# A perceiver layer on one core: the first loads, the norm of x and the rotation tables in another order

## What was changed

x and the identity are issued behind unit 11 instead of unit 16. The norm of x stands on DVE behind the split of unit 14, and the root on ScalarE behind the cast of unit 15. DVE fills one block of `pt_hi` with zeros at the very start, and TensorE runs eight matmuls on it, into a bank of `ps` that nothing else uses yet, before its first product. That first product is written in the order high by high, rest of Wk by high, high by rest of ctx, each with a wait of its own. The tables `cosk` and `sink` are loaded behind Wq and the tables of Q, ahead of the masks. On TensorE the transposes of the normed x come ahead of the seeds, the three chunks of V between them and Q move behind Q (five chunks before the transposes of Q, three after). On DVE `xt_lo` comes ahead of the rotations, and the rotation of Q ahead of both of K; `k_lo` of each half follows its own rotation, `q_lo` stands between. On ScalarE `xt_hi` comes two casts earlier, and the two `k_hi` come behind the copy of V's left half and `q_hi`, ahead of the copy of V's right half.

```diff
-X_AFTER = 16
+X_AFTER = 11
+NORM_AFTER, ROOT_AFTER = 14, 15
+WARM = 8
...
@@ sync @@
                 if n == X_AFTER:
                     sp.dma_start(soft[:, 0:D], x).then_inc(x_in, 16)
                     sp.dma_start(ident[:, :], ident_d).then_inc(x_in, 16)
-            sp.dma_start(cosk[:, :], cos_k).then_inc(tab_in, 16)
-            sp.dma_start(sink[:, :], sin_k).then_inc(tab_in, 16)
             for i in range(W_U):
                 load_pro(FIRST_W + i, wq_u[0, i])
             sp.dma_start(cosq[:, :], cos_q).then_inc(qtab_in, 16)
             sp.dma_start(sinq[:, :], sin_q).then_inc(qtab_in, 16)
+            sp.dma_start(cosk[:, :], cos_k).then_inc(tab_in, 16)
+            sp.dma_start(sink[:, :], sin_k).then_inc(tab_in, 16)
             load_mask(0)
@@ tensor @@
+            pe.wait_ge(warm_set, 1)
+            for i in range(WARM):
+                nc.tensor.matmul(blk(ps, 0), pt_hi[:, 0:P], blk(pt_hi, 0), start=True, stop=True)
+            first = (blk(wk_hi, 0, P), blk(wk_lo, 0, P), blk(ctx_hi, 0), blk(ctx_lo, 0))
+            pe.wait_ge(unit_hi, 2)
+            nc.tensor.matmul(blk(pk, 0), first[0], first[2], start=True, stop=False)
+            pe.wait_ge(unit_lo, 1)
+            nc.tensor.matmul(blk(pk, 0), first[1], first[2], start=False, stop=False)
+            pe.wait_ge(unit_lo, 2)
+            nc.tensor.matmul(blk(pk, 0), first[0], first[3], start=False, stop=False)
             for c in range(CH):
-                k_project(0, 0, chunks=(c,), ctx_at=lambda c: first_unit("ctx", c), again=False)
+                if c > 0:
+                    k_project(0, 0, chunks=(c,), ctx_at=lambda c: first_unit("ctx", c), again=False)
                 v_project(0, 0, first_unit("wv", c // 4) + 1, chunks=(c,), again=False)
...
             pe.wait_ge(x_in, 32)
-            for n in range(2):
-                mm = nc.tensor.matmul(blk(py, n), ident[:, :], blk(soft, n), start=True, stop=False)
-            mm.then_inc(seeded, 1)
             pe.wait_ge(ln_out, 1)
             for n in range(2):
                 for c in range(4):
                     mm = nc.tensor.transpose(ps[:, n * UW + c * P:n * UW + (c + 1) * P],
                                              soft[:, D + n * UW + c * P:D + n * UW + (c + 1) * P], ident[:, :])
                 mm.then_inc(xt_ps, 1)
-            v_project(0, 1, chunks=range(0, 3), again=False)
+            for n in range(2):
+                mm = nc.tensor.matmul(blk(py, n), ident[:, :], blk(soft, n), start=True, stop=False)
+            mm.then_inc(seeded, 1)
             pe.wait_ge(xt_l, 2)
             q_project(0, lambda j: Unit(FIRST_W + j), again=False)
-            v_project(0, 1, chunks=range(3, 7), again=False)
+            v_project(0, 1, chunks=range(0, 5), again=False)
             q_transposes(0, again=False)
-            v_project(0, 1, chunks=range(7, CH), again=False)
+            v_project(0, 1, chunks=range(5, CH), again=False)
             v_transposes(0, 0)
@@ scalar @@
             for n, kind, j in PROLOGUE:
                 unit(Unit(n), blk({"wk": wk_hi, "wv": wv_hi, "ctx": ctx_hi}[kind], j))
-            root(1)
-            for j in range(4):
+                if n == ROOT_AFTER:
+                    root(1)
+            for j in range(2):
                 unit(Unit(FIRST_W + j), blk(w_hi, j))
-            for n in range(2):
-                act.wait_ge(xt_ps, n + 1)
-                nc.scalar.copy(blk(xt_hi, n), blk(ps, n)).then_inc(xt_h, 1)
-            for j in range(4, W_U):
+            for h in range(2):
+                act.wait_ge(xt_ps, h + 1)
+                nc.scalar.copy(blk(xt_hi, h), blk(ps, h)).then_inc(xt_h, 1)
+            for j in range(2, W_U):
                 unit(Unit(FIRST_W + j), blk(w_hi, j))
-            k_his(0, again=False)
             act.wait_ge(seeded, 1)
-            act.wait_ge(ln_out, 1)
             vt_copy(0, 0)
             q_his_0(0, again=False)
+            k_hi_part(0, 0, again=False)
+            k_hi_part(0, 1, again=False)
             vt_copy(0, 1)
@@ vector @@
+            nc.vector.memset(blk(pt_hi, 0).bitcast(F32), 0.0).then_inc(warm_set, 1)
             nc.vector.memset(ones[:, :], 1.0).then_inc(ones_set, 1)
             for n, kind, j in PROLOGUE:
                 unit(Unit(n), *{"wk": (wk_hi, wk_lo), "wv": (wv_hi, wv_lo), "ctx": (ctx_hi, ctx_lo)}[kind], j)
-            dve.wait_ge(x_in, 32)
-            layer_norm(soft[:, 0:D], soft[:, D:2 * D], 1, 1)
+                if n == NORM_AFTER:
+                    dve.wait_ge(x_in, 32)
+                    layer_norm(soft[:, 0:D], soft[:, D:2 * D], 1, 1)
             for j in range(2):
                 unit(Unit(FIRST_W + j), w_hi, w_lo, j)
+            for h in range(2):
+                lo(blk(xt_lo, h), blk(ps, h), blk(xt_hi, h), xt_l, (xt_h, h + 1))
+            for j in range(2, W_U):
+                unit(Unit(FIRST_W + j), w_hi, w_lo, j)
+            dve.wait_ge(qtab_in, 32)
+            rotate_q(0)
             dve.wait_ge(tab_in, 32)
             rotate(0, 0, again=False)
-            for n in range(2):
-                lo(blk(xt_lo, n), blk(ps, n), blk(xt_hi, n), xt_l, (xt_h, n + 1))
-            for j in range(2, W_U):
-                unit(Unit(FIRST_W + j), w_hi, w_lo, j)
+            k_lo_part(0, 0)
+            q_lo_0(0)
             rotate(0, 1)
-            dve.wait_ge(qtab_in, 32)
-            rotate_q(0)
-            k_los(0)
-            q_lo_0(0)
+            k_lo_part(0, 1)
```

More of the change, by code:

```diff
@@ L182, in perceiver_kernel @@
         unit_hi, unit_lo = sem("unit_hi"), sem("unit_lo")
-        ones_set = sem("ones_set")
+        ones_set, warm_set = sem("ones_set"), sem("warm_set")
         ln_bn, ln_ag, ln_var, ln_rstd, ln_out = (sem(n) for n in ("ln_bn", "ln_ag", "ln_var", "ln_rstd", "ln_out"))
@@ L453, in last_out_project @@
                         mm.then_inc((x1_left, x1_all)[n], 1)
+            pe.wait_ge(warm_set, 1)
[8 more added lines that the diff above has]
+            nc.tensor.matmul(blk(pk, 0), first[0], first[3], start=False, stop=False)
             for c in range(CH):
-                k_project(0, 0, chunks=(c,), ctx_at=lambda c: first_unit("ctx", c), again=False)
+                if c > 0:
+                    k_project(0, 0, chunks=(c,), ctx_at=lambda c: first_unit("ctx", c), again=False)
                 v_project(0, 0, first_unit("wv", c // 4) + 1, chunks=(c,), again=False)
-            k_project(0, 1, ctx_at=lambda c: first_unit("ctx", CH + c), again=False)
+            second_half = lambda c: first_unit("ctx", CH + c)
+            k_project(0, 1, ctx_at=second_half, again=False)
             pe.wait_ge(x_in, 32)
-            for n in range(2):
-                mm = nc.tensor.matmul(blk(py, n), ident[:, :], blk(soft, n), start=True, stop=False)
-            mm.then_inc(seeded, 1)
             pe.wait_ge(ln_out, 1)
@@ L614, in root, with k_hi_part, k_his @@
                 nc.scalar.activation(c["rec"], c["log"], ACT.Exp, scale=-0.5).then_inc(ln_exp, 1)
-            def k_his(m, again=True):
+            def k_hi_part(m, b, again=True):
+                act.wait_ge(k_rot, KB * m + b + 1)
+                if again:
+                    act.wait_ge(scored, 4 * m)
+                nc.scalar.copy(blk(k_hi, b), blk(krot, b)).then_inc(k_h, 1)
+            def k_his(m):
                 for b in range(KB):
[L618 to L621, removed]
+                    k_hi_part(m, b)
             def vt_copy(m, b):
@@ L847, in rotate, with k_lo_part @@
                 nc.vector.tensor_tensor(blk(krot, b), blk(krot, b), kswap[:, :], ALU.add).then_inc(k_rot, 1)
+            def k_lo_part(m, b):
+                lo(blk(k_lo, b), blk(krot, b), blk(k_hi, b), k_l, (k_h, KB * m + b + 1))
             def k_los(m):
                 for b in range(KB):
-                    lo(blk(k_lo, b), blk(krot, b), blk(k_hi, b), k_l, (k_h, KB * m + b + 1))
+                    k_lo_part(m, b)
             def v_los(m):
```

## What the kernel has to compute

```
x = x + attention(layernorm(x), ctx, ctx, mask, wq, wk, wv, wo)
x = x + autocorrelation(layernorm(x))
x = x + lora_experts(layernorm(x), A, B, Wr)

attention:  q = rope(query @ wq)            32 heads of 128
            k = rope(key @ wk)               8 heads of 128
            v = value @ wv                   8 heads of 128
            softmax(q @ k.T / sqrt(128) + mask) @ v, then @ wo
```

## Baseline

| | |
|---|---|
| median of 3 runs | 609.62 us (608.45 to 609.72) |
| the profiled execution | 608.23 us |
| its span, first to last instruction | 606.4 us |
| mean granted TensorE clock in it | 0.998 |
| TensorE busy | 592.1 us, 98% |
| DVE busy | 422.4 us, 70% |
| ScalarE busy | 276.6 us, 46% |

### Its profile

The page is one execution under the profiler, slowest core; times in us unless marked ns, Lnnn a source line. Parts: engine busy times, 40 slices in busy tenths (PEclk is TensorE's granted clock), DMA queues, the critical chain, the costliest instruction groups (busy, mean ns, idle before and its releaser), DMA issues.

```text
span 606.4 us, 9149 instructions
## 1 busy us (share of the span) xinstructions
PE 592.1 (98%) x2990; PEld 495.1 (82%) x2991; DVE 422.4 (70%) x886; ACT 276.6 (46%) x517; POOL 0.2 (0%) x4
## 2 busy tenths in 40 slices
PE   6989999999999999999999999999999999999996
PEld 5678888888888888888888888888888888888773
DVE  6798669393965939478795848578484857848665
ACT  6536253352724426263755426263342626334444
POOL 0000000000000000000000000000000000000000
PEclk9999999999999999999999999999999999999999
DMA  8855114051320515024471515113151421312520
GB/s 280 316 160 176 53 49 159 0 173 35 115 92 5 168 35 173 35 74 136 139 209 36 173 36 152 56 53 120 35 173 35 143 65 47 126 35 70 208 71 35
DMA packets 34401, 64.41 MB, mean 106 GB/s; under 512 B 3984, under 2 KB 4368, under 8 KB 34256
## 3 DMA queue, kind: packets, MB, share of 16 engines
q1 hardware_dynamic: 34384, 64.20, 32.9%
HBM read 63.66 MB, written 0.52 MB: 106 GB/s over the span
## 4 chain that ended last, share of the span: by engine, by line
PE 89%; DVE 5%; DMA 3%; issue 1%; ACT 1%; SPq 0%; DVEq 0%; ACTq 0%
PE pa L323 9%; PE pa L321 9%; PE pa L322 9%; PE pk L323 8%; PE pk L322 8%; PE pk L321 8%; PE ps L321 7%; PE ps L323 7%; PE ps L322 7%; PE pa L406 4%; PE py L321 2%; PE py L323 2%; PE py L322 2%; PE pa L356 2%; DMA raw<-ctx_u_dram 2%
## 5 line engine op out<-in xcount | busy, mean ns | idle before, releaser
L321 PE MATMUL pk<-ctx_hi,wk_lo 128*128 128x512 f32 x256 | 103.1, 403 | 5.3 <-DVE ctx_lo L804 5.3
L891 DVE CUSTOM_DVE_ANT_0 soft<-ps,maskt 128x512 f32<-128x512 f32 x64 | 43.7, 686 | 83.2 <-PE pa L356 72.9
L321 PE MATMUL pa<-ctx_hi,wv_lo 128*128 128x512 f32 x256 | 101.0, 395 | 0.0
L323 PE MATMUL pk<-ctx_hi,wk_hi 128*128 128x512 f32 x256 | 100.5, 392 | 0.0
L322 PE MATMUL pk<-ctx_lo,wk_hi 128*128 128x512 f32 x256 | 100.4, 392 | 0.0
L322 PE MATMUL pa<-ctx_lo,wv_hi 128*128 128x512 f32 x256 | 100.2, 392 | 0.0
L323 PE MATMUL pa<-ctx_hi,wv_hi 128*128 128x512 f32 x256 | 100.1, 391 | 0.0
L804 DVE TENSOR_TENSOR w_lo<-raw,w_hi 128x512 fp32r<-128x512 f32 x128 | 79.8, 682 | 0.2
L606 ACT CAST w_hi<-raw 128x512 fp32r<-128x512 f32 x128 | 72.8, 621 | 6.4 <-DMA raw<-wq_u_dram 3.3
L626 ACT COPY soft<-pa 128x512 f32<-128x512 f32 x32 | 18.7, 584 | 121.7 <-PE pa L323 121.6
L321 PEld LDWEIGHTS pk<-ctx_hi,wk_lo 128*128 128x128 f32 x256 | 48.4, 189 | 14.8 <-DVE ctx_lo L804 5.3
(11 more groups left out here) (148 smaller groups left out, 973.5 us busy)
## 6 DMA issues: line engine op xcount, KB each, us to landing
raw<-wkv_u_dram SPq DMA_DIRECT2D x64, 256.0 KB, 3.6
raw<-wq_u_dram SPq DMA_DIRECT2D x64, 256.0 KB, 3.5
raw<-wo_u_dram SPq DMA_DIRECT2D x64, 256.0 KB, 3.5
raw<-ctx_u_dram SPq DMA_DIRECT2D x32, 256.0 KB, 3.9
maskt<-mask_dram SPq DMA_DIRECT2D x4, 256.0 KB, 5.5
q<-tab_f_dram SPq DMA_DIRECT2D x1, 1024.0 KB, 4.8
inverse<-tab_i_dram SPq DMA_DIRECT2D x1, 514.0 KB, 5.7
soft<-x_dram SPq DMA_DIRECT2D x1, 512.0 KB, 4.1
```

The costliest lines, as they stand in the source:

```text
L321: nc.tensor.matmul(acc, st_lo, mv_hi, start=first, stop=False)
L323: return nc.tensor.matmul(acc, st_hi, mv_hi, start=False, stop=last)
L891: nc.vector.tensor_tensor_reduce(out=blk(soft, i), in0=blk(ps, i % 2), in1=blk(maskt, i % 2), scale=1.0, scalar=LOWEST, op0=ALU.add, op1=A ...
```

## Expected

TensorE bounds the kernel (89% of the chain), while loads and other engines set the pace inside the head. Schedule +2.4 and clock +1.8 make +4.2 us, on the median 609.62 giving 613.8 us, range 610.4 to 616.6.

## On the chip

The edit cost 0.93% of the run time.

The changed kernel takes 614.74 us (median of 6 runs, 613.09 to 617.19) against 609.59 us for the kernel before: ratio 1.0093, 95% interval 1.0069 to 1.0117. The change makes it slower, by 5.2 us between the medians and 5.7 us by the ratio (the ratio's interval is 4.2 to 7.1 us); +4.2 us and 613.8 were forecast, with a range from 610.4 to 616.6.

A forecast was written before the change was run, and what follows sets the result against it.

The forecast's parts named there:

- Zeros and first product: TensorE's start: zeros raise the clock by about 6.5 us, but TensorE waits for its data, so 0 to 0.4 us gained.
- x behind unit 11: Loads: x and identity ahead of units 12 to 16 delay them 1.6 us (2.1 less 0.5 for idle room).
- t: Time when unit 14's split ends on DVE: 18.0 us, bounds 16.4 to 18.5, against 16.43 before.
- The norm holds back units 15 to 19: On DVE: these splits queue behind the 3.58 us norm, so unit 19 is split at 24.9 instead of 22.9.
- The rotations behind Q: DVE waits 2.3 us for Q, then 9.35 us in series; ScalarE adds 3.05, making head 1's K 2.4 us later.
- KN: The mark of the first matmul of head 1's K on TensorE: 44.00 before, forecast at 46.4.
- first stretch: TensorE without work for 3.55 us between chunks 2 and 3 of K(0,1); a clock fall there would cost 2.3 us.
- The schedule's slip, 2.4 us: Head 1's first K and the softmax start 2.4 us later, with bounds of +0.8 to +2.9.
- Tables last: Tables loaded behind Wq land by 33 us, needed at 36, so free; each us after 36 would cost one.
- The clock: TensorE's clock falls once, in the second stretch, for 1.8 us (1.5 to 2.2).
- second stretch: TensorE from V's end at 39.9 to KN at 46.4: 2.1 us of work in 6.5; clock fall costs 1.8 us.
- second rival: The clock falls in both stretches: 2.4 + 1.8 + 2.3 = 6.5 us slower, 616.1 us; chance 0.20.

The follow-up runs named there:

- first-filled kernel: The changed kernel with 12 more matmuls on zeros only behind chunk 2 of K(0,1): 614.55 us, ratio 1.0084.
- norm-only kernel: The kernel before with only x behind unit 11, the norm behind unit 14 and the root behind unit 15: 608.79 us, ratio 0.9997.
- both stretches filled: The changed kernel with 12 more matmuls on zeros in each of TensorE's two thin stretches (also called the filled one): 612.25 us, ratio 1.0058.
- rotation-only pair: The kernel before with only the rotation part, tables late (613.69 us, ratio 1.0080) or loaded ahead of Wq as before (613.27 us, 1.0078).
- single-filled ones: The first-filled kernel (614.55 us, ratio 1.0084) and the second-filled kernel (615.43 us, ratio 1.0102).
- second-filled kernel: The changed kernel with 12 more matmuls on zeros only between S0 and V's second transposes in the first step: 615.43 us, ratio 1.0102.
- two kernels whose waits were filled throughout: The change with both stretches filled (1.0058); the kernel before with x and norm behind unit 14, rotation first, zeros, first product, 12 matmuls behind chunk 2 (0.9971).

## Afterwards

### Why the prediction held, step by step

**Zeros and first product: worth nothing.** Right. Alone they change the time by nothing (0.9998); the spacing is down to 0.24 by 5.5 us, a little sooner than the 6.5 forecast. In the first-filled kernel it stayed at 0.43 until 11 us for all the zeros, so the early clock is not certain either.

**x behind unit 11: mis-sized.** The sum had unit 14's split end at t = 18.0, bounds 16.4 to 18.5. The norm, which follows it at once, starts at 18.97 in the changed kernel, and at 18.09, 18.63, 19.12, 19.30, 19.52 and 20.08 in six other profiles with x there. So t is near 19.1 and mostly above the upper bound. From unit 11's cast to unit 12's it is 2.77 us; three and a quarter units' worth at 0.85 us. The 0.5 us that I took off for room in the queue did not show. How much of the miss is x's is open: in the changed kernel the units ahead of x came 0.6 us later too (10.41 for 9.80 in the earlier trace rows), which the move of x cannot have caused, and in the four profiles with x behind unit 16 the norm, which follows unit 19 there, starts anywhere from 22.8 to 24.1.

**The norm holds back units 15 to 19.** Right as a mechanism: five splits in a row behind it (22.55, 3.09 us), and TensorE's gap 3.19 us, ended by `ctx_lo`. It costs nothing by itself, as the norm-only kernel shows; the text put 2 us of unit 19 against an earlier norm, which is that balance. The 6 us to spare that the text gave Wq's later loads are not there in the norm-only kernel, where DVE waits 2.01 us for them; in the changed kernel DVE has `xt_lo` to wait for at that time anyway.

**The rotations behind Q.** Right, and the heart of it: DVE idle 2.31 us ahead of L887 (2.3 forecast), TensorE's wait for the copy 2.86 us (3.2 forecast), 0.80% by this part alone. From the start of Q's rotation to KN it is 12.44 us in the changed kernel, 12.4 in the sum. That the 2.31 us fit so well is luck: the forecast had them without a fall in the first stretch, and the trace has one; with both stretches filled, which is the case of the sum, DVE is idle for 1.23 us, since the last rests of Wq are done at 33.25 and not at 31.6. Nothing hangs on it, as Q comes later still.

**The schedule's slip, 2.4 us: probably too small.** Without falls it measured 3.3 us in the trace and 3.5 us in the runs, with 2.4 at the very end of the interval. In that trace t was 18.1, so x explains little of it there: 0.4 us come from the transposes starting at 25.99 for 25.6, 0.2 us more by Q's end, and 0.3 us from `sink`, for which DVE waited at 36.83. The forecast had the tables land by 33 and called them free; they were not quite, in this kernel.

**Tables last.** Free in the changed kernel as profiled (no wait for them, as Q is later), 0.28 us in the filled one, nothing that the times tell in the rotation-only pair.

**The clock.** The forecast put one fall in the second stretch, 1.8 us. The typical run pays 2.1 us, by mean clock for about one spell. In the profiled execution each of two spells costs 2.8 us, since matmuls stay 0.43 us apart from KN on to 56; in the two single-filled ones it is 1.6. But which stretch takes it was wrong as told: the first takes it as well, and the profiled execution has both, which was the second rival (616.1 forecast, 617.19 measured for that one execution). So that one term of 1.8 us is near the typical price of 2.1 is in part luck. The Trainium skill, "TensorE: Matmul & The Clock Gate" (section on HAM oscillation), says that an idle gap between bursts brings back the throttled clock. By that rule the trace agrees, with 0.55 and 0.50 granted behind the two stretches.

**The whole.** +4.2 us forecast, +5.2 (medians) to +5.7 (ratio) measured; the schedule was short by some 1 us, the clock by 0.3, which is far inside its uncertainty. The time alone does not tell the forecast from the second rival, +6.5: by the ratio it is nearer to the rival. The mean clocks do, as five of six runs lack half of what the run with two falls lacks.

### What to carry to other kernels

Where loads and one helper engine set the pace, sum that engine's queue from the last load to the first work of the steady state; an operand that comes earlier is worth nothing if the queue behind it has been made to wait for it. Taking idle time from the start of such a queue pays only if it doesn't come back later as a wait for the engine that it feeds. On TensorE a wait of 3 us can have a second price, its clock afterwards (0.6 to 2.8 us here), and a wait that has to stay can be filled with matmuls on zeros. Here that was seen to pay only where both such waits were filled.

### What the runs showed of the hardware that was not expected

- Filling one of two thin stretches gave nothing that can be told (1.0084 and 1.0102 against 1.0093), filling both 0.35%. In the one profile of each, the fall stood in the stretch left open.
- A fall came behind a wait of only 2.02 us in the norm-only kernel (clock 0.72 from 25 to 30), while a wait as long left it at 1.00 in the trace of before. In the second-filled kernel it came right behind the zeros, at a wait of 2.07 us before V's first product (0.78 from 5 to 10). A wait's length alone does not tell.
- Matmuls on zeros can bring the clock up and hold it as matmuls on data do: 0.24 us apart at 5.5 us behind eight of them in the changed kernel (though 0.43 until 11 us in the first-filled one), and a mean clock of 0.998 to 1.000 in all 18 runs of the two kernels whose waits were filled throughout.
